# The gate of a Mamba layer taken time-major, and two residuals added as the first product of TensorE's accumulation

## The edit

- The states are summed by transposing products, so that Y comes out time-major: time on the partitions, 128 channels along the row, for both halves of the batch.
- The skip term is two products per channel group with a diagonal matrix of D (`d_tap`, built once by ScalarE) that open Y's accumulation. VectorE only multiplies by the gate.
- The gate z is projected time-major, as 4 products of 512 columns per batch in place of 8 of 256.
- The gated result lies in `sz`; TensorE transposes it back in two halves (`gated_turned`, into bank QF or QA) and ScalarE copies each half to `u` (`gated_out`), before the output projection.
- For the first and the third norm, an identity product of 512 columns with the residual opens the accumulation in QA and QF. Both norms take their statistics from PSUM, and ScalarE normalises from PSUM to SBUF.
- `acc` takes the memory of `base2`, with waits for that; `base2` waits for the feed-forward's end of the batch before.

```diff
+        d_tap = sb("d_tap", [P, NC, P])
...
-        acc = sb("acc", [P, QT, D])
+        acc = base2
...
+        YT = Y[:, 0:T].rearrange("p (q d) -> p q d", q=QT)
+        gated = [t[:, :, :].rearrange("p c t -> p (c t)").rearrange("p (q d) -> p q d", q=QT) for t in sz]
...
             def base2_(b):
                 pool.wait_ge(aff1_d.sem, aff1_d.at(b, 2))
-                if ff_c.at(b - 1, 1, True):
-                    pool.wait_ge(ff_c.sem, ff_c.at(b - 1, 1))
+                if ff_f.at(b - 1, 1, True):
+                    pool.wait_ge(ff_f.sem, ff_f.at(b - 1, 1))
+                if b < L6 and acc_st.at(b - 1, 16, True):
+                    pool.wait_ge(acc_st.sem, acc_st.at(b - 1, 16))
...
+            def gated_out(b, p, half, bank):
+                act.wait_ge(gT_f.sem, gT_f.at(b, half + 1))
+                s.activation(u[p][:, 2 * half:2 * half + 2, :], pair(bank), ACT.Copy).then_inc(gT_c.sem, 1)
...
-            def normalise(b, i, src):
+            def normalise(b, i, dst, src):
                 act.wait_ge(root_d[i].sem, root_d[i].at(b, 4))
-                for q in range(QT):
-                    ins = s.activation(src[:, q, :], src[:, q, :], ACT.Identity, bias=off[:, i, q:q + 1], scale=rs[:, i, q:q + 1])
+                if i == 2 and settled.at(b - 1, 1, True):
+                    act.wait_ge(settled.sem, settled.at(b - 1, 1))
+                for q in range(QT):
+                    ins = s.activation(dst[:, q, :], src[:, q, :], ACT.Identity, bias=off[:, i, q:q + 1], scale=rs[:, i, q:q + 1])
...
+                for c in range(NC):
+                    ins = s.activation(d_tap[:, c, :], ident[:, :], ACT.Copy, scale=d_par[:, c:c + 1])
...
                     conv_out(s + 1, 1 - p, 1)
+                if exists(s - 1):
+                    gated_out(s - 1, 1 - p, 1, QA)
                 if exists(s) and s > 0:
                     decay(s, p, 3)
...
                 if exists(s - 2):
-                    normalise(s - 2, 2, x2[p])
+                    normalise(s - 2, 2, x2[p], pair(QF))
                 if exists(s + 2) and s > -2:
                     x_in(s + 2, 0)
+                if exists(s):
+                    gated_out(s, p, 0, QF)
...
                 if exists(s):
                     decay(s, p, 14)
...
             def in_proj(b, f):
...
+                else:
                     for k in range(KD):
+                        ins = mm(PB[:, :], xt[:, k, rows_half(f - 2)], w_in[:, k, DI:], start=k == 0, stop=k == KD - 1)
...
+            def skip_(b, p, c):
+                if y_d.at(b, c, True):
+                    pe.wait_ge(y_d.sem, y_d.at(b, c))
+                else:
+                    pe.wait_ge(a_exp.sem, 2)
+                for q in range(QT):
+                    mm(YT[:, q, :], u[p][:, c, rows_half(q)], d_tap[:, c, :], start=q == 0, stop=False, skip_group_check=True)
+
             def sum_(b, t):
                 gr, c = t % NG, t // NG
-                if gr == 0:
-                    if y_d.at(b, c, True):
-                        pe.wait_ge(y_d.sem, y_d.at(b, c))
                 pe.wait_ge(outflow_d.sem, outflow_d.at(b, t + 1))
                 for n in range(SG):
-                    ins = mm(Y[:, 0:T], ident[:, :], hb[t % NH][:, n, :],
-                             start=gr == 0 and n == 0, stop=gr == NG - 1 and n == SG - 1, skip_group_check=True)
+                    for q in range(QT):
+                        ins = mm(YT[:, q, :], hb[t % NH][:, n, rows_half(q)], ident[:, :], is_transpose=True,
+                                 start=False, stop=gr == NG - 1 and n == SG - 1, skip_group_check=True)
                 ins.then_inc(sum_d.sem, 1)
 
+            def gated_turned(b, p, half, bank):
+                if half == 0:
+                    pe.wait_ge(y_d.sem, y_d.at(b, 2))
+                    if norm_d[2].at(b - 2, 1, True):
+                        pe.wait_ge(norm_d[2].sem, norm_d[2].at(b - 2, 1))
...
+                else:
+                    pe.wait_ge(y_d.sem, y_d.at(b, NC))
...
+                for i in range(2):
+                    c = 2 * half + i
+                    for q in range(QT):
+                        ins = tr(pair(bank)[:, i, rows_half(q)], gated[p][:, q, c * P:(c + 1) * P], ident[:, :])
+                ins.then_inc(gT_f.sem, 1)
+
             def out_proj(b, p):
...
+                pe.wait_ge(gT_c.sem, gT_c.at(b, 2))
+                pe.wait_ge(res_in.sem, res_in.at(b, 16))
+                mm(QA[:, :], ident[:, :], x1[p][:, :, :].rearrange("p q d -> p (q d)"), start=True, stop=False, skip_group_check=True)
...
             def ffn2(b, chunks):
...
+                    if n == 0:
+                        pe.wait_ge(aff1_d.sem, aff1_d.at(b, 3))
+                        mm(QF[:, :], ident[:, :], base2[:, :, :].rearrange("p q d -> p (q d)"), start=True, stop=False, skip_group_check=True)
...
             def x2T(b, p):
                 pe.wait_ge(norm_d[3].sem, norm_d[3].at(b, 1))
+                pe.wait_ge(gT_c.sem, gT_c.at(b + 2, 1))
                 turned(x2[p], QF, x2T_f)
...
             def turn(s, p):
...
-                if exists(s):
+                if exists(s - 1):
+                    gated_turned(s - 1, 1 - p, 1, QA)
+                if exists(s):
+                    skip_(s, p, 0)
                     sum_(s, 0)
+                    sum_(s, 1)
                 if exists(s - 1):
                     out_proj(s - 1, 1 - p)
                 if exists(s + 1) and s >= 0:
                     in_proj(s + 1, 3)
-                if exists(s):
-                    sum_(s, 1)
...
                     in_proj(s + 2, 1)
                 if exists(s):
+                    gated_turned(s, p, 0, QF)
+                    skip_(s, p, 3)
                     sum_(s, 12)
...
             def tail():
...
+                gated_turned(L7, 1, 1, DA1[0])
                 out7(2)
                 out7(3)
...
             def y(b, p, c):
                 dve.wait_ge(gate_d.sem, gate_d.at(b, 1))
                 dve.wait_ge(sum_d.sem, sum_d.at(b, NG * (c + 1)))
-                v.scalar_tensor_tensor(Y[:, 0:T], u[p][:, c, :], d_par[:, c:c + 1], Y[:, 0:T],
-                                       ALU.mult, ALU.add).then_inc(y_du.sem, 1)
-                dve.wait_ge(y_du.sem, y_du.at(b, c + 1))
-                v.tensor_tensor(u[p][:, c, :], Y[:, 0:T], sz[p][:, c, :], ALU.mult).then_inc(y_d.sem, 1)
+                at = slice(c * P, (c + 1) * P)
+                v.tensor_tensor(gated[p][:, :, at], YT, gated[p][:, :, at], ALU.mult).then_inc(y_d.sem, 1)
...
             def ln0(b, p):
                 dve.wait_ge(out_f.sem, out_f.at(b, 1))
-                dve.wait_ge(res_in.sem, res_in.at(b, 16))
-                v.tensor_tensor(x1[p][:, :, :], pair(QA), x1[p][:, :, :], ALU.add).then_inc(r0_d.sem, 1)
-                dve.wait_ge(r0_d.sem, r0_d.at(b, 1))
-                moments(0, x1[p], b)
+                moments(0, pair(QA), b)
...
             def ln2(b, p):
                 dve.wait_ge(ff_f.sem, ff_f.at(b, 1))
-                dve.wait_ge(aff1_d.sem, aff1_d.at(b, 3))
-                if settled.at(b - 1, 1, True):
-                    dve.wait_ge(settled.sem, settled.at(b - 1, 1))
-                v.tensor_tensor(x2[p], pair(QF), base2[:, :, :], ALU.add).then_inc(ff_c.sem, 1)
-                dve.wait_ge(ff_c.sem, ff_c.at(b, 1))
-                moments(2, x2[p], b)
+                moments(2, pair(QF), b)
```

More of the change, by code:

```diff
@@ L152, in decoder_kernel @@
         k_pool = sig("k_pool")
-        k_scaled = sig("k_scaled")
         xt_in = sig("xt_in", 16)
@@ L174, in decoder_kernel @@
         sum_d = sig("sum_d", NTAU)
-        y_du = sig("y_du", NC)
+        gT_f, gT_c = sig("gT_f", 2), sig("gT_c", 2)
         y_d = sig("y_d", NC)
@@ L179, in decoder_kernel @@
         v_f, v_c, kT_f, kT_c = sig("v_f"), sig("v_c"), sig("kT_f"), sig("kT_c")
-        out_f, r0_d = sig("out_f"), sig("r0_d")
+        out_f = sig("out_f")
         x1T_f, x1T_c, qT_f, qT_c = sig("x1T_f"), sig("x1T_c"), sig("qT_f"), sig("qT_c")
@@ L186, in decoder_kernel @@
         x2aT_f, x2aT_c, h_f, h_c = sig("x2aT_f"), sig("x2aT_c"), sig("h_f", 4), sig("h_c", 4)
-        ff_f, ff_c = sig("ff_f"), sig("ff_c")
+        ff_f = sig("ff_f")
         stat1 = [sig(f"stat1_{i}", QT) for i in range(4)]
@@ L496, in base2_ @@
                 pool.wait_ge(aff1_d.sem, aff1_d.at(b, 2))
-                if ff_c.at(b - 1, 1, True):
-                    pool.wait_ge(ff_c.sem, ff_c.at(b - 1, 1))
+                if ff_f.at(b - 1, 1, True):
+                    pool.wait_ge(ff_f.sem, ff_f.at(b - 1, 1))
+                if b < L6 and acc_st.at(b - 1, 16, True):
+                    pool.wait_ge(acc_st.sem, acc_st.at(b - 1, 16))
+                pool.sem_inc(tick, 1)
                 g.tensor_tensor(base2[:, :, :], x2a[:, :, :], row(B2), ALU.add).then_inc(aff1_d.sem, 1)
@@ L670, in z_in @@
             def z_in(b, p, f):
-                if f == 0 and y_d.at(b - 2, NC, True):
```

(67 more changed lines are left out.)

## The program it belongs to

```python
xz = jnp.einsum('bld,ed->ble', x, in_proj_w)
x_in, z = jnp.split(xz, 2, axis=-1)
...
def step(h, inp):
    d_t, b_t, c_t, u_t = inp
    h = h * jnp.exp(d_t[:, :, None] * A) + (d_t * u_t)[:, :, None] * b_t[:, None, :]
    y = jnp.einsum('bdn,bn->bd', h, c_t)
    return (h, y)
...
y = ys.swapaxes(0, 1) + u * D_param
y = y * _silu(z)
return jnp.einsum('bld,ed->ble', y, out_proj_w)
```

## The kernel as it stood

| what | before |
|---|---|
| median of 3 runs | 1104.54 us |
| the profiled execution: its time, its span | 1106.44 us, 1104.7 us |
| TensorE busy over the span | 955.0 us (86%) |
| VectorE busy | 838.1 us (76%) |
| GpSimd busy | 746.9 us (68%) |
| ScalarE busy | 631.5 us (57%) |
| granted TensorE clock, mean | 0.951 |

### Its profile

The page is one execution under the profiler, slowest core; times in us unless marked ns, Lnnn a source line. Parts: engine busy times, 40 slices in busy tenths (PEclk is TensorE's granted clock), DMA queues, the critical chain, the costliest instruction groups (busy, mean ns, idle before and its releaser), DMA issues. The chain is left out here.

```text
span 1104.7 us, 17544 instructions
## 1 busy us (share of the span) xinstructions
PE 955.0 (86%) x4878; PEld 799.0 (72%) x4878; DVE 838.1 (76%) x1640; ACT 631.5 (57%) x1560; POOL 746.9 (68%) x648
## 2 busy tenths in 40 slices
PE   6698979999999999999988989705999899999386
PEld 4476758788888888888866877605878787788264
DVE  0669999999999999999999984663655555555277
ACT  4776686785875876866855543403645455555200
POOL 1444585757679889888988886563777777777500
PEclk9698999999999999999989989967999999999799
DMA  7472764835115224224143112438998989988486
GB/s 241 172 244 91 233 197 153 262 106 172 41 35 179 77 64 150 72 96 142 39 142 96 43 61 74 160 111 273 328 305 261 293 287 284 295 277 258 157 341 265
DMA packets 118252, 195.46 MB, mean 177 GB/s; under 512 B 17476, under 2 KB 83170, under 8 KB 115714
## 3 DMA queue, kind: packets, MB, share of 16 engines
q1 hardware_dynamic: 79682, 134.54, 37.8%
q0 software_dynamic: 16512, 35.19, 8.7%
q10 hardware_dynamic: 21952, 24.51, 6.9%
HBM read 155.21 MB, written 75.64 MB: 209 GB/s over the span
## 5 line engine op out<-in xcount | busy, mean ns | idle before, releaser
L462 POOL TENSOR_TENSOR inf_all<-bc_all,du 128x1024 f32<-128x1024 f32 x128 | 300.6, 2367 | 97.0 <-DVEq L1666 48.5
L1668 DVE TENSOR_TENSOR_SCAN DA<-DA,inf_all 128x1024 f32<-128x1024 f32 x128 | 293.1, 2290 | 15.6 <-ACT DA L725 12.7
L2223 POOL DMA_INDIRECT yp_dram<-u,sz x216 | 212.9, 986 | 79.3 <-issue 41.7
L1123 PE MATMUL Y<-hb_all,ident 128*128 128x256 f32 x1024 | 247.3, 389 | 12.5 <-DVE u L1684 12.5
L1123 PEld LDWEIGHTS Y<-hb_all,ident 128*128 128x128 f32 x1024 | 197.2, 195 | 44.8 <-DVE u L1684 16.4
L725 ACT ACTIVATE DA<-dl,a_neg 128x255 f32<-128x255 f32 x512 | 211.9, 461 | 0.2
L2290 ACT ACTIVATE u<-DA,sz 128x256 f32<-128x256 f32 x216 | 102.6, 475 | 112.6 <-DMA yp_dram<-u,sz 79.6
L1675 DVE TENSOR_TENSOR hb_all<-DA,bc_all 128x1024 f32<-128x1024 f32 x128 | 155.8, 1218 | 8.2 <-DVE DA L1668 1.0
L2258 PE MATMUL DA<-hb_all,sz 128*128 128x256 f32 x432 | 136.6, 398 | 18.8 <-ACT sz L2283 17.7
L2251 PE MATMUL DA<-sz,hb_all 128*128 128x128 f32 x864 | 132.9, 277 | 2.9 <-issue 2.9
L2251 PEld LDWEIGHTS DA<-sz,hb_all 128*128 128x128 f32 x864 | 114.3, 193 | 3.7 <-issue 3.3
(11 more groups left out here) (460 smaller groups left out, 1589.3 us busy)
## 6 DMA issues: line engine op xcount, KB each, us to landing
hb_all<-in_w_moe SPq DMA_DIRECT2D x216, 256.0 KB
bc_all<-bc_dram SPq DMA_DIRECT2D x32, 1024.0 KB, 5.9
inf_all<-xe_dram SPq DMA_DIRECT2D x216, 140.0 KB
bc_all<-yp_dram SPq DMA_DIRECT2D x16, 1024.0 KB, 6.9
xe_dram<-zeros ACTq DMA_DIRECT2D x2, 7420.0 KB, 26.0
xe_dram<-zeros ACTq DMA_DIRECT2D x1, 7560.0 KB, 27.1
yp_dram<-u,sz POOLq DMA_INDIRECT x216
xt<-in_xT SPq DMA_DIRECT2D x8, 256.0 KB, 5.8
```

The lines of the kernel that those rows point to most:

```text
L462: g.tensor_tensor(inf[(b * NTAU + t) % NI][:, :, :], bc[gr][:, 0, :, :], du[p][:, c, :].unsqueeze(1).to_broadcast([P, SG, T]), ALU.mult).t ...
L1123: ins = mm(Y[:, 0:T], ident[:, :], hb[t % NH][:, n, :], start=gr == 0 and n == 0, stop=gr == NG - 1 and n == SG - 1, skip_group_check=True)
L1668: v.tensor_tensor_scan(da[:, :], da[:, :], inf[(b * NTAU + t) % NI][:, :, :].rearrange("p n t -> p (n t)"), 0.0, ALU.mult, ALU.add).then_i ...
L2223: g.indirect_dma_start(yp_dram, bass.IndirectOffsetOnAxis(ap=pid[:, half * UNROLL + s_:half * UNROLL + s_ + 1], axis=0), ys[s_][:, :], Non ...
```

## A guess before measuring

VectorE was taken as the limit, with TensorE having to keep pace. Turns save 24 us, hand-over and tail give 7 to 8 back, leaving about 17: 1087 us, 8 times in 10 between 1074 and 1101.

## Timing with the edit

The kernel now needs 1.3% less time.

The changed kernel takes 1090.24 us, median of 4 runs (1088.76 to 1093.2), against 1104.45 us (4 runs, 1101.55 to 1105.68) beside it: a ratio of 0.9867, 95% interval 0.9841 to 0.9892. That is 14.2 us less, 2.8 us short of the 17 us forecast.

A forecast was written before the change was run, and what follows sets the result against it.

The forecast's parts named there:

- Both engines held the turns before, and both had to get shorter: Overlapped turns of the first part: VectorE busy 68.35 and TensorE 69.15 of 70 us, so both must get shorter.
- the sums: TensorE, per batch: 128 records at 235 ns, 30 us, become 128 transposes at about 150 ns, 19 us.
- TensorE gets 5 us a batch shorter: TensorE, per batch: shorter sums minus the added products leave 5 us less, more than VectorE loses.
- The skip products: TensorE, per batch: eight added products of two records at about 156 ns, 2.5 us.
- the transposes back: TensorE, per batch: eight added transposes of the gated result, 1.2 us.
- the two 512-wide identity products: TensorE, per batch: two added products for the residuals, about 0.9 us each.
- The 512-wide gate projection: TensorE: projecting the gate in 512 columns costs as much as before.
- VectorE stays the limit after: Overlapped turns: TensorE loses more work per batch than VectorE, so VectorE stays the limit.
- A full turn loses 3.4 us: VectorE, six full turns: skip-term instructions and two residual adds go, 3.2 us, about 3.4 with gaps, each turn.
- Handing over from TensorE to ScalarE to TensorE costs 1 us a turn: Before the output projection, ahead of decays in ScalarE's order: the new hand-over costs an estimated 1 us a turn.
- The tail costs 1 to 2 us: In the tail, the last batch's hand-over is on the chain and costs 1 to 2 us.
- the first two: The first two turns lose about 4 us together.

## Looking back

### Why the prediction was right, and which of its terms were not

**Both engines held the turns before, and both had to get shorter: right as far as the runs go, and this is the main cause of the gain.** With TensorE busy 77.7 of 78.5 us a turn and VectorE 76.5, VectorE's work could only be cut to any use once TensorE had room. Moving only the two residual adds from VectorE to TensorE took 1.4 us from VectorE and made the kernel slower, 1108.9 against 1105.2 us (ratio 1.003, interval 1.0006 to 1.0054), with turns of 79.4 us. Leaving the transpose flag off the sums, with all of VectorE's relief kept, gave 1134.2 us in one run, with TensorE busy 82.6 us of a turn of 83.7. With room on TensorE and less work on VectorE together the kernel took 1090.2 us: TensorE's work in a turn fell from 77.7 to 69.2 us, and in that room VectorE's relief became time. With the two adds put back on VectorE it took 1095.2 us. No run shortened TensorE's work alone, so that this would have gained nothing is argued and not shown; nor does a run take alone the new order of TensorE's products.

**TensorE gets 5 us a batch shorter: right in sign, too small.** It got 8.5 us shorter in a full turn. Counted from start to start in turn 4, the sums went from 28.0 to 14.8 us, 13.2 us less where the prediction had 11, since a transposing product in a long row takes 116 ns and not the 150 ns read from short groups of them. The skip products cost 1.9 us and not 2.5, the transposes back 1.0 us (1.2 forecast), and the two 512-wide identity products 1.8 us together, as forecast. The 512-wide gate projection was to cost as much as before; 16.5/34 is 485 ns a record against two of 239 ns, so that held.

**VectorE stays the limit after: right for the full turns.** With 2.96 us more work for TensorE in a full turn, that turn was 0.09 us longer. In the first three turns the same extra products cost 1.1 to 2.4 us, which the prediction did not see.

**A full turn loses 3.4 us: this step failed.** It lost 0.9 to 2.8 us, about 1.8 in turns 4 and 5. The instructions went as forecast, 3.0 to 3.2 us of VectorE's time, but the prediction took the durations of those that stayed as fixed. Two of them, the index cast and the first softplus step, now begin deeper under a running inflow of GpSimd and last until it ends, 0.67 and 0.48 us a turn longer in turns 4 and 5; a wait of 0.4 us a turn for an inflow is new as well. Moving one inflow and two scatters in GpSimd's program, with no other change, brought the two instructions to 0.17 and 1.22 us, VectorE from 74.5 to 73.25 us and turn 4 from 76.78 to 75.63 us. So GpSimd, busy 69 us of 77 and not named in the prediction, took part in setting the turn: not by its own work, but by where its inflows stand against VectorE's instructions. The rule on this in the Trainium skill, "SBUF — State Buffer", section "Who interferes with whom", where the instruction that issues second waits in full, agrees with these rows.

**Handing over from TensorE to ScalarE to TensorE costs 1 us a turn: too large, on the other side.** VectorE waited 3.7 us for decays from 200 to 550 us, after 3.2 us before, and 11.4 us from 60 to 200 us, after 9.5: 2.4 us in all over some six turns. ScalarE does stand at the new copies, 2.9 and 2.5 us in turn 3, but it had that time.

**The tail costs 1 to 2 us: not settled.** From the last scan to the end it took 455.0 us after 454.7, and from the last scan to the experts' first product 108.2 us after 107.1. Other kernels with the same tail took 106.1 to 107.7 us for the latter, so one execution of each can't tell a cost of this size.

So the total came out near (17 us forecast, 14.2 measured) in part by luck. Six full turns gave 12.0 us and not 20.4, the first two 3.2 us and not 4: 9.2 us less than forecast, where the prediction had taken 7 to 8 us off, most of it for a hand-over that cost less than half of that. So a loss put on the hand-over had about the size of one that arose elsewhere. Of the 8.4 us that the full turns fell short, 3.1 us came back in turns 4 to 6 when GpSimd's order was changed; waits for inflows, the slightly smaller saving of work and turn 6 hold more of it, and the rest was not taken apart.

One part is read from traces only: turn 6 gained least, 0.85 us. In it TensorE stood idle for 6.0 us before 552.97, its granted clock was 0.50 (1.2 GHz) from 551 to 559 us, and VectorE waited 0.8 us for the router's product at the end:

```profile
551.00:559.00 8.00, 3.96 (x17) 3.56 (x18) 7.33 (x10) 4.46 (x10) 7.30 (x11) 0.50 0.69 238
```

With two extra transposes on TensorE before each sum, the same place had 4.5 us of idle time and a granted clock of 0.79 over the 8 us, VectorE did not wait for the router's product, and the turn was 0.93 us shorter, 76.85 us. These are two single traces, but they suggest that making TensorE idle for long cost some of the gain through its clock. Why the extra work for TensorE costs time in the first three turns is left open.

### What to carry to other kernels

When two engines are both over 97% busy, count what a change does to each, and expect nothing, or a loss, from moving work from one to the other; the change that pays is the one that first makes room on the engine that is to take the work. Then look at the third engine: durations on VectorE were not constants beside GpSimd here, so compare the durations of the same instruction within one trace (0.17 and 1.08 us for one cast) before taking them into a sum. Summing float32 tiles over states by transposing products with the identity, where the transposed layout can be used, cost one record here where an ordinary product cost two.

### What the runs showed of the hardware that I had not expected

- A float32 transposing product added to what stands in PSUM took 127 ns for 128x128 in long rows by busy time (116 ns from start to start), and the ordinary one two records of 120 ns (113 ns).
- The index cast (128x16 elements) took 0.17 to 1.30 us over the runs, and a softplus step of 128x1024 took 1.21 to 3.20 us; each long one began while a GpSimd inflow of 2.36 us ran, and ended after it. An inflow that began 0.27 us ahead of the softplus step cost VectorE 2 us.
- TensorE had no work for 6.0 us up to 552.97; its granted clock was 0.50 from 551 to 559 us, where turns 3 to 5 of the same execution held 1.00. After 4.5 us of idle time at the same place, in the kernel with extra transposes, it was 0.79.
